# Second token tile of the down product as two 64-column tiles, for experts of at most 192 tokens

## The diff under test

For an expert with a load of at most 192 tokens, whose second token tile holds at most 64 rows, the down product of that tile is made by two 64-column tiles of TensorE: the same 64 tokens are the stationary operand of both, the first takes output columns 0 to 255 and writes partitions 0 to 63, the second takes columns 256 to 511 and writes partitions 64 to 127. Scaling and the row addition of this tile then work on 128 half rows of 256 values, with row numbers of half rows that the slots carry in two more columns. The 64 rows are loaded twice, once to each half of the partitions. The load of rows is issued as four DMAs for every expert, and the choice between the bodies is one of three.

```diff
+HALF, DH = P // 2, D // 2
-WIDTHS = (CAP, 2 * P, 2 * P - 32, 2 * P - 64)
+HALF, DH = P // 2, D // 2
+WIDTHS = (CAP, 2 * P, 2 * P - 32, P + HALF)
...
             load = eng.value_load(t.load[0:1, ds(e, 1)], min_val=0, max_val=T)
             with eng.If(load > (CT - 1) * P):
-                body(CT)
+                body(CT, False)
             with eng.Else():
-                body(CT - 1)
+                with eng.If(load > P + HALF):
+                    body(CT - 1, False)
+                with eng.Else():
+                    body(CT - 1, True)
...
+            half_rows = d["y"].rearrange("r (h c) -> (r h) c", h=2)
 
             def add_rows(e, p):
-                def body(n):
+                def body(n, halved):
                     pool.wait_ge(eo_ready, 2 + CT * (e + 1))
-                    pool.wait_ge(meta_ready, 2 * (e + 1))
+                    pool.wait_ge(meta_ready, 4 * (e + 1))
                     pool.sem_inc(adding, 1)
                     for s in range(n):
+                        if s == 1 and halved:
+                            pool.indirect_dma_start(out=half_rows, out_offset=bass.IndirectOffsetOnAxis(ap=back[p][:, s:s + 1], axis=0),
+                                                    in_=eo[p][:, s, 0:DH], in_offset=None, compute_op=ALU.add).then_inc(added, 16)
+                            continue
                         pool.indirect_dma_start(out=d["y"], out_offset=bass.IndirectOffsetOnAxis(ap=back[p][:, s:s + 1], axis=0),
                                                 in_=eo[p][:, s, :], in_offset=None, compute_op=ALU.add).then_inc(added, 16)
...
             def load_rows(e, p):
-                def body(n):
-                    act.dma_start(xs[p][:, 0:n, :], d["slots"][ds(e * CAP, n * P), :].rearrange("(s p) d -> p s d", p=P)).then_inc(xs_in[p], 16)
+                def rows(at, n):
+                    return d["slots"][ds(e * CAP + at, n), :]
+
+                def body(n, halved):
+                    act.dma_start(xs[p][0:HALF, 1, :], rows(P, HALF)).then_inc(xs_in[p], 16)
+                    act.dma_start(xs[p][HALF:P, 1, :], rows(P if halved else P + HALF, HALF)).then_inc(xs_in[p], 16)
+                    if n == CT:
+                        act.dma_start(xs[p][:, 0, :], rows(0, P)).then_inc(xs_in[p], 16)
+                        act.dma_start(xs[p][:, 2, :], rows(2 * P, P)).then_inc(xs_in[p], 16)
+                    else:
+                        act.dma_start(xs[p][0:HALF, 0, :], rows(0, HALF)).then_inc(xs_in[p], 16)
+                        act.dma_start(xs[p][HALF:P, 0, :], rows(HALF, HALF)).then_inc(xs_in[p], 16)
                 by_load(act, e, body)
 
             def reload(e, p):
 
-                act.wait_ge(meta_ready, 2 * (e + 1))
+                act.wait_ge(meta_ready, 4 * (e + 1))
                 act.wait_ge(tp_ready, CT * (e + 1))
                 load_rows(e + 2, p)
...
             def take_meta(j, e, p):
-                def body(n):
-                    dve.wait_ge(xs_in[p], 16 * (j + 1))
+                def body(n, halved):
+                    dve.wait_ge(xs_in[p], 64 * (j + 1))
                     dve.tensor_copy(weight[p][:, 0:n], xs[p][:, 0:n, ds(e + WCOL, 1)].rearrange("p s o -> p (s o)")).then_inc(meta_ready, 1)
-                    dve.tensor_tensor(back[p][:, 0:n], xs[p][:, 0:n, IDCOL], t.spare_row[:, 0:n], ALU.max).then_inc(meta_ready, 1)
+                    if not halved:
+                        dve.tensor_tensor(back[p][:, 0:n], xs[p][:, 0:n, IDCOL], t.spare_row[:, 0:n], ALU.max).then_inc(meta_ready, 3)
+                        return
+                    dve.tensor_tensor(back[p][:, 0:1], xs[p][:, 0:1, IDCOL], t.spare_row[:, 0:1], ALU.max).then_inc(meta_ready, 1)
+                    for k in range(2):
+                        at = slice(HALF * k, HALF * (k + 1))
+                        dve.tensor_tensor(back[p][at, 1:2], xs[p][at, 1:2, IDCOL + 1 + k], t.spare_row[at, CT:CT + 1], ALU.max).then_inc(meta_ready, 1)
                 by_load(dve, e, body)
...
                         dve.wait_ge(out_done, 2 * CT + CT * e + s + 1)
+                        if s == 1 and halved:
+                            dve.tensor_scalar(eo[p][:, s, 0:DH], po[(CT * p + s) % 2][:, 0:DH], weight[p][:, s:s + 1], None, ALU.mult).then_inc(eo_ready, rest(n, s))
+                            continue
                         dve.tensor_scalar(eo[p][:, s, :], po[(CT * p + s) % 2][:, :], weight[p][:, s:s + 1], None, ALU.mult).then_inc(eo_ready, rest(n, s))
...
                         for k, (f, m) in enumerate(FT0):
+                            if s == 1 and halved:
+
+                                for c in range(2):
+                                    mm = pe.matmul(po[(CT * p + s) % 2][HALF * c:HALF * (c + 1), 0:DH], h[p][0:m, k, P:P + HALF],
+                                                   wd[p][0:m, k, DH * c:DH * (c + 1)], start=(k == 0), stop=(k == NF - 1))
+                                continue
                             mm = pe.matmul(po[(CT * p + s) % 2][:, :], h[p][0:m, k, s * P:(s + 1) * P], wd[p][0:m, k, :], start=(k == 0), stop=(k == NF - 1))
                         mm.then_inc(out_done, rest(n, s))
...
-        "spare_row": (np.arange(CT)[None, :] * P + np.arange(128)[:, None]).astype(np.float32),
+        "spare_row": np.concatenate([np.arange(CT)[None, :] * P + np.arange(128)[:, None],
+                                     2 * (P + np.arange(128)[:, None] % HALF) + np.arange(128)[:, None] // HALF], 1).astype(np.float32),
...
-        "row_ids": np.ascontiguousarray(np.broadcast_to((CAP + np.arange(TT)[None, :, None] * P + np.arange(128)[:, None, None]).astype(np.float32), (128, TT, RW - IDCOL))),
+        "row_ids": np.ascontiguousarray(((CAP + np.arange(TT)[None, :, None] * P + np.arange(128)[:, None, None]) * np.array([1, 2, 2, 0]) + np.array([0, 0, 1, 0])).astype(np.float32)),
```

More of the change, by code:

```diff
@@ L856, in hidden, with body @@
                         dve.tensor_tensor(h[p][0:m, k, 0:w], sg[q][0:m, 0:w], pu[q][0:m, 0:w], ALU.mult).then_inc(h_ready, 1)
-                def body(n):
-                    dve.wait_ge(meta_ready, 2 * (e + 1))
+                def body(n, halved):
+                    dve.wait_ge(meta_ready, 4 * (e + 1))
                     for s in range(n):
                         dve.wait_ge(out_done, 2 * CT + CT * e + s + 1)
+                        if s == 1 and halved:
+                            dve.tensor_scalar(eo[p][:, s, 0:DH], po[(CT * p + s) % 2][:, 0:DH], weight[p][:, s:s + 1], None, ALU.mult).then_inc(eo_ready, rest(n, s))
+                            continue
                         dve.tensor_scalar(eo[p][:, s, :], po[(CT * p + s) % 2][:, :], weight[p][:, s:s + 1], None, ALU.mult).then_inc(eo_ready, rest(n, s))
@@ L885, in transposes, with body @@
             def transposes(j, e, p):
-                def body(n):
-                    pe.wait_ge(xs_in[p], 16 * (j + 1))
+                def body(n, halved):
+                    pe.wait_ge(xs_in[p], 64 * (j + 1))
                     for s in range(n):
@@ L2158, in build @@
         t.gates = ph.sb("gates", [P, 4])
-        t.spare_row = ph.sb("spare_row", [P, CT])
+        t.spare_row = ph.sb("spare_row", [P, CT + 1])
         t.spare_to = ph.sb("spare_to", [P, CT], U32)
```

## What the kernel has to compute

```python
C = CAP_FACTOR * ((A + E - 1) // E)          # A = 2048 * 6, E = 64: C = 384
...
buf = jnp.zeros((E, C, D), x.dtype).at[se, pos_c].add(jnp.where(valid[:, None], x[st], jnp.zeros((), x.dtype)))
g = jnp.einsum('ecd,efd->ecf', buf, w_gate)
u = jnp.einsum('ecd,efd->ecf', buf, w_up)
eo = jnp.einsum('ecf,edf->ecd', jax.nn.silu(g) * u, w_down)
gathered = eo[se, pos_c] * (sw * valid.astype(sw.dtype))[:, None]
y = jnp.zeros_like(x).at[st].add(gathered).reshape(B, S, D)
```

## The kernel as it stood

| | before |
|---|---|
| time, median of 3 runs (lowest to highest) | 3000.84 us (2993.9 to 3002.14) |
| the profiled execution | 2999.0 us, span 2997.3 us |
| TensorE busy in the span | 2710.7 us (90%) |
| the first mixture, 454 to 1397 us | 943 us, TensorE busy 938.5 us |
| granted TensorE clock there | 0.99 to 1.00 |
| DMA share there | 0.70 to 0.76 |
| scaling one 128 x 512 tile on VectorE (L862) | 748 ns |
| metadata operations on VectorE (L842, L843) | 0.17 and 0.15 us each |
| one issue of a load of rows (L804) on the ScalarE queue | 0.40 to 0.45 us |

### Profiler output for the unedited kernel

The page is one execution under the profiler, slowest core; times in us unless marked ns, Lnnn a source line. Parts: engine busy times, 40 slices in busy tenths (PEclk is TensorE's granted clock), DMA queues, the critical chain, the costliest instruction groups (busy, mean ns, idle before and its releaser), DMA issues. The chain is left out here.

```text
span 2997.3 us, 52469 instructions
## 1 busy us (share of the span) xinstructions
PE 2710.7 (90%) x15206; PEld 1854.4 (62%) x15207; DVE 1242.3 (41%) x3890; ACT 1030.6 (34%) x3134; POOL 1173.4 (39%) x1639
## 2 busy tenths in 40 slices
PE   7899979999999999996798898998988864999997
PEld 3454437777777767774566666666666561555554
DVE  6541111111111211111477767767677834343433
ACT  1220001111111111110477777777777810112211
POOL 1115702322222323232475766757657614112222
PEclk9999989999999999998899999999999965999999
DMA  7597626777777767775723615426235007354552
GB/s 260 211 419 295 242 95 191 237 232 223 225 221 222 236 198 229 220 230 141 201 75 87 145 50 124 119 59 142 77 77 141 2 2 278 119 181 160 186 186 79
DMA packets 211789, 510.66 MB, mean 170 GB/s; under 512 B 29284, under 2 KB 72548, under 8 KB 201376
## 3 DMA queue, kind: packets, MB, share of 16 engines
q1 hardware_dynamic: 153744, 361.44, 37.8%
q0 software_dynamic: 38032, 89.79, 11.7%
q10 hardware_dynamic: 19840, 57.32, 5.5%
HBM read 330.76 MB, written 184.52 MB: 172 GB/s over the span
## 5 line engine op out<-in xcount | busy, mean ns | idle before, releaser
L1174 POOL TENSOR_SCALAR q_prob<-q_prob,q_norm 128x256 f32<-128x256 f32 x1024 | 493.6, 500 | 339.8 <-DVE q_norm L1408 339.5
L762 POOL DMA_INDIRECT rows_added<-e_eo,e_back x129 | 200.0, 1551 | 732.5 <-DVE e_eo L862 693.4
L920 PE MATMUL e_po<-e_wd,e_h 128*128 128x512 f32 (+1 forms) x774 | 343.5, 593 | 1.2 <-issue 0.7
L905 PE MATMUL e_pg<-e_xt,e_wg 128*128 128x224 f32 (+6 forms) x1536 | 312.3, 347 | 4.4 <-DVE e_h L856 3.0
L368 PE MATMUL q_tps<-g_ident,q_prob 128*128 128x128 f32 x2048 | 280.4, 280 | 39.6 <-POOL q_prob L1174 37.7
L799 ACT ACTIVATE e_sg<-e_pg 128x192 f32<-128x192 f32 (+6 forms) x192 | 66.2, 347 | 714.3 <-PE e_pg L905 518.6
L908 PE MATMUL e_pu<-e_xt,e_wu 128*128 128x224 f32 (+6 forms) x1536 | 310.2, 345 | 0.0
L1393 DVE CUSTOM_DVE_ANT_0 q_masked<-q_score,q_mask 128x256 f32<-128x256 f32 x512 | 196.6, 421 | 246.1 <-PE q_score L1546 235.9
L905 PEld LDWEIGHTS e_pg<-e_xt,e_wg 128*128 128x128 f32 (+1 forms) x1536 | 268.3, 182 | 48.6 <-issue 33.4
L368 PEld LDWEIGHTS q_tps<-g_ident,q_prob 128*128 128x128 f32 x2048 | 221.3, 142 | 105.2 <-POOL q_prob L1174 77.1
L1299 ACT ACTIVATE q_prob<-q_masked,q_ntop 128x256 f32<-128x256 f32 x512 | 256.7, 504 | 70.5 <-DVE q_ntop L1406 68.9
(11 more groups left out here) (250 smaller groups left out, 3978.9 us busy)
## 6 DMA issues: line engine op xcount, KB each, us to landing
e_wg<-in_w_gate SPq DMA_DIRECT2D x64, 704.0 KB, 4.5
e_wu<-in_w_up SPq DMA_DIRECT2D x64, 704.0 KB, 6.2
expert_slots<-z_zero SPq DMA_DIRECT2D x32, 1160.0 KB
e_xs<-expert_slots ACTq DMA_DIRECT2D x63, 580.0 KB, 7.1
e_wd<-in_w_down SPq DMA_DIRECT2D x128, 256.0 KB, 8.0
q_ks<-split SPq DMA_DIRECT2D x128, 256.0 KB, 5.6
x_wgu<-in_gate_up SPq DMA_DIRECT2D x15, 2048.0 KB, 9.0
split<-q_high SPq DMA_DIRECT2D x80, 256.0 KB, 2.6
```

Source lines behind the costliest of these rows:

```text
L762: pool.indirect_dma_start(out=d["y"], out_offset=bass.IndirectOffsetOnAxis(ap=back[p][:, s:s + 1], axis=0), in_=eo[p][:, s, :], in_offset= ...
L905: mm = pe.matmul(pg[q][0:m, 0:w], wg[p][:, c, f:f + m], xt[p][:, c, 0:w], start=(c == 0), stop=(c == DC - 1))
L920: mm = pe.matmul(po[(CT * p + s) % 2][:, :], h[p][0:m, k, s * P:(s + 1) * P], wd[p][0:m, k, :], start=(k == 0), stop=(k == NF - 1))
L1174: pool.tensor_scalar(half, half, norm[u % 2][:, k:k + 1], 1.0, ALU.mult, ALU.mult).then_inc(prob_ready, 1)
```

## Measured

Slower: a run takes 2.9% more time than it did.

| | before | after |
|---|---|---|
| time, median of 6 runs (lowest to highest) | 2999.76 us (2986.51 to 3003.11) | 3083.64 us (3078.56 to 3086.81) |
| the profiled execution | 2999.0 us | 3078.56 us, span 3076.8 us |
| first mixture, from the first down product to the start of the last | 942.4 us | 970.8 us |
| second mixture, from the first transpose of rows to the start of the last down product | 435.3 us | 488.5 us |

The ratio is 1.0286, with a 95% interval of 1.027 to 1.0302. The two stages account for it: 28.4 us in the first mixture, where the change acts, and 53.2 us in the second, whose lines the change does not touch; all else together is 2 us shorter.

What follows compares the result with a forecast made beforehand. TensorE was taken to set the first mixture's pace, at 14.7 us per expert. Tiles saving 37 us, less 15 us for the second loop and extra loads, gave 22 us less: 2979 us, between 2963 and 3002.

Steps and rivals of the forecast that it cites:

- Column tiles run side by side: First mixture, down product: the halved second tile's two column tiles overlap, saving 1.2 us per narrow expert, 37 us in all.
- The second loop sets the pace of narrow experts: First mixture: scaling, row additions, landing and next metadata hold narrow experts at 13.5 us, against about 12.7 on TensorE.
- The price of four issues: First mixture: ScalarE's four loads add some 1.5 us before each expert's first silu; with the loop, 15 us lost.
- The unchanged stage: Second mixture, lines untouched by the change: the prediction's sum had no term for it.
- The strongest way to the other side: First mixture: late silu stalls most of 64 experts, tiles overlap poorly, about 0.25 us lost each, 3016 us; slower given 0.11.

## Looking back

### Why the prediction of a faster kernel was wrong

The prediction was 2979 us, a gain of 22 us, with 3002 us as its upper bound; the kernel took 3083.64 us, a loss of 84 us. Two causes make it. In the first mixture ScalarE issues its four loads of rows ahead of the silu that TensorE waits for: with these loads moved behind the silus the stage took 925.0 us instead of 970.8, so their place cost 46 us. In the second mixture VectorE's job loop had been moved by the longer code ahead of it, and VectorE stood still in its turns while packets of instructions were loaded: moved on by 48 more instructions (semaphore increments that nothing waits for), the loop ran without them and the stage took 440.1 us instead of 488.5, so this cost 48 us. Against them stand the 17 us by which the first mixture, with the loads moved, is shorter than before. Some 5 us of the loss in the second mixture are not accounted for.

- **Column tiles run side by side: right.** It was taken from the attention, where 32-column tiles take 34 ns an instruction against 136 ns for full ones. The halved tile takes 1.45 us where a full second tile took 2.58, a factor of 1.78; 1.33 us and 0.15 for the change of tiling had been forecast. The Trainium skill, page "TensorEngine Tiling (Array Packing)", section "Theoretical Speedup", gives up to 2 for a dimension of at most 64; the trace's 1.78 agrees. The saving was 1.04 us per narrow expert (4.12 us for the down product instead of 5.16) and not 1.2: the full tile was priced at its 2.66 us of listed duration and not at its pace of 2.58, and the full tile ahead of the pair takes 0.09 us longer. VectorE saves 0.27 us in scaling the halved tile (0.476 us instead of 0.750), where 0.34 had been put.

- **The second loop sets the pace of narrow experts: wrong.** Scaling, row additions, landing and next metadata, seen to turn in 14.2 us before, were expected to hold narrow experts at 13.5 us. With the loads moved behind the silus, most narrow experts follow each other at 12.8 to 12.9 us, TensorE's own time (12.7 in the forecast, whose terms add up to 12.8), and the loop keeps up. The 14.2 us was no floor: at that time TensorE itself gave a new expert only each 13.83 us, and a loop that waits for TensorE shows TensorE's period.

- **The price of four issues: the mechanism was named, its size was not. This is the term that failed in the first mixture.** It was rightly read that three more loads on ScalarE come ahead of the first silu, for all 64 experts, and that the slack to TensorE's third column group was about 1 us. They were priced at 1.5 us and, together with the loop, at 15 us in all; by these very numbers, 0.5 us beyond the slack in each of 64 experts would have been 32 us. They cost 2.1 us between the metadata and the silu (5.43 against 3.33 us), twice the slack, and the waits of TensorE for hidden values rose from 3.0 to 39.7 us. Moving the same four loads behind the silus shortened the first mixture from 970.8 to 925.0 us; putting four loads into the kernel before lengthened it from 942.4 to 981.0. The first of these runs also takes the wait for the metadata away from ahead of the silu; what that wait has of the 46 us was not measured by itself. The waits for hidden values are only a part of the 46 us: the longest, of 5.5 to 6.5 us, are followed by some 3 us at a granted clock of 0.50, which is 1.2 GHz, and in others the weights, asked for when a down product ends, arrived up to 1.4 us late.

- **What also eats slack.** The second row addition of an expert now and then starts 8 to 10 us after the first instead of 1.85, in both kernels and at about the same expert (issue at 864.6 before, 874.1 after). Before, TensorE had no wait from it at this expert; after, with the slack used up by the issues, the wait was 5.46 us and that expert took 22.88 us instead of 15.11. The same happens three times, and the three experts took 17 of the 28.4 us by which the stage grew. With four loads and no column tiles the same three took 16 us more than before; with the loads behind the silus two of them took no longer than before, and the third, two behind the expert of 384 tokens, still made TensorE wait 5.4 us. What holds GpSimd there is not known; it isn't a load of instructions, as in neither kernel a packet of them is in the queues from 550 to 1360 us.

- **The unchanged stage: put at nothing, without a reason. This is the other step that failed, and the larger half.** The sum has no term for the rest of the kernel, whose lines the change does not touch. The change makes VectorE's program 74 instructions longer ahead of the second mixture, whose job loop has 326 (both counted in the compiled programs). In the kernel before, the queue of instructions has no packet after 2700 us; after, it has 36, and in every second job, once in a turn of the loop of two jobs, VectorE stops for 5 to 8 us when the job begins and in most of them for 4 to 5 us at its first gate operation, where both were about 1 us. From 2700 us on TensorE waits up to 10.7 us for it, 41.4 us in all where it waited 3.7, and works slower just after: 4.54 us for the gate product at a granted clock of 0.61, 2.74 us at 1.00. With 58 such idle instructions put into the kernel before at that place the stage went from 435.3 to 474.0 us; with 48 put into the changed kernel it came back from 488.5 to 440.1. The 58 leave the loop 16 instructions short of its place in the changed kernel, and whether that is why they give 38.7 us and not 53.2 is open. The Trainium skill, page "Runtime: NRT & Kernel Launch", section "Instruction fetch mechanics", says that such an engine holds 512 instructions in two blocks of 256, and that a branch to a target outside them has to fetch it first. An estimate from these figures: a loop of 326 instructions fits or not by where it begins, and there are beginnings for which it fits in the kernel before, does not with 58 or 74 instructions ahead, and fits again with 74 and 48. That is what the packets show; that the boundary of a block is the reason was not itself measured.

- **The strongest way to the other side** was given as a late silu in most experts with tiles that overlap poorly, 3016 us. A late silu did stall TensorE, but in 25 waits of up to 6.5 us and not in most of the 64 experts, and the tiles overlapped well; the slower second mixture was missing.

With the loads behind the silus and the 48 instructions, both causes away, the kernel took 2986.64 us against 2997.92, a gain of 11 us: half of what was forecast. Of the 32 us that the tiles save (31 x 1.04) the first mixture keeps 20, and the second is 3 us longer than before. Of the 12 us between, 5 lie at the expert ahead of the one with 384 tokens, where the four loads now hold up ScalarE's copies of the transposed rows; 1.5 lie at the second expert, 1.2 two behind the expert of 384 tokens, and the rest is spread over the others in tenths of a microsecond.

### What to carry to other kernels

Ask of every added DMA issue what stands behind it in the same engine's program: a few issues of 0.65 us ahead of an operation that the slowest engine waits for cost more than they look. Behind it they cost almost nothing here, until at one expert they stood ahead of another operation that it waited for. A loop measured beside a slower engine shows that engine's period, so what it could do alone has to be added up from its parts or tried. And a change that adds instructions moves all the code after them; when an untouched stage with a loop gets slower, look first at the instruction queue's packets in that stage, and try a few idle instructions ahead of it.

### What the runs showed of the hardware

- On ScalarE, issues of DMAs whose address hangs on a register follow each other at 0.65 us (611.80 for the first, 613.74 for the fourth), though one shows as 0.48 us.
- 128-column tiles followed by 64-column ones cost little at the change: the full tile ahead of the pair takes 2.67 us where it took 2.58.
- A job loop of 326 VectorE instructions ran with no more than one packet of instructions or with 33 to 36 over some ten jobs, depending on 48 or 58 idle instructions ahead of it. With the packets VectorE stood still in every second job, for 5 to 9 us at its start and mostly for 3.5 to 5 us at its first gate operation.
